# Graph attention in one launch: loads in two queues, another order on ScalarE and VectorE, four output pairs

## The chip, the core and the metric

One core of a Trainium2 chip. TensorE multiplies matrices (PE in the profile; PEld is its loading of weights), VectorE (DVE) and ScalarE (ACT) work elementwise and read the accumulators, GpSimd (POOL) works elementwise on SBUF alone, and SyncE (SP) issues transfers. The metric is the time of one execution on the device, in microseconds (us); lower is better.

## The reference, cut to what matters

`x` is 128 graphs of 128 tokens of 384 features in float32, `adj` a mask of 128 by 128 for each graph. There are six heads of 64 features.

```python
h = jnp.maximum(_layernorm(x, axis=-1), 0.0)
q, k, v = (heads(h @ W + b) for W, b in ((Wq, bq), (Wk, bk), (Wv, bv)))
scores = jnp.einsum('bhqd,bhkd->bhqk', q, k) / np.sqrt(64)
probs = jax.nn.softmax(scores + jnp.where(adj, 0.0, NEG)[:, None], axis=-1)
ctx = jnp.einsum('bhqk,bhkd->bhqd', probs, v)
return x + (merge(ctx) @ Wf + bf)
```

## The kernel before, in words

Every float32 operand of a large product is split in two float16 halves, high and low, and a product is the sum of three: high by high, low by high, high by low. The weights are first scaled by a power of two, which is taken from the largest row sum: `matrix_peak` (L512) takes each row's largest absolute value on VectorE, `with_bias` (L517) adds a sixteenth of the bias's, `sum_peak` (L711) sums over rows with a product by ones, and `scales` (L523) makes the power of two. `matrix_hi` (L417, ScalarE) and `matrix_lo` (L505, VectorE) then make the halves. The value bias goes through Wf once, in float32 (`bias_through`, L715: three products of 128 by 384), into a bias that GpSimd adds to the residual.

The work is a pipeline over graphs, written out by hand: each engine runs `slot(g)` for g = -2 to 125 in its own order, and in one slot each stage works on another graph. A slot of TensorE (L785) holds three chunks of projections (`chunk(k, c)`, k = g + 2; even k is Q, odd k is K, for a pair of graphs), in even slots the scores of both graphs of a pair (`score`, L743), the values of graph k, the output product of graph g - 8 (`project_out`) and the product of probabilities and values of graph g - 2 (`mix_values`). The accumulators are few: three banks take chunks, values and outputs in turn, so that TensorE waits for VectorE's low half of an earlier user before it writes: values(k) waits for the low half of chunk(k, 0), the next slot's first chunk for that of chunk(k, 2).

On ScalarE a slot (L459) is in this order: the norm of x (`normalise_x`), the high half of the exponentials of graph g - 1 (`high_half`), three chunks' high halves, the values' high half, and six exponentials of graph g. On VectorE (L606) it is: moments of x, the chunks' low halves with masking and row maxima of the scores between them, the low half of the exponentials (`low_half`: in an even slot after chunk 0, in an odd one at the end), the values' low half, the residual (`add_residual`) and the softmax quotient (`normalise`). GpSimd splits h and the context in halves, works out the factors of the norm, widens the mask and adds the bias to the residual.

SyncE's one queue carries all loads, stores and the three kinds of transposing transfers, called turns here: of h (`turn_h`, four slots ahead of its use), of the exponentials (`turn_p`) and of the context (`turn_c`). At the start it issues

```python
load_x(0)
load_w(0, Wq)
load_w(2, Wv)
load_w(3, Wf)
load_x(1)
load_w(1, Wk)
load_adj(0)
load_adj(1)
```

and then the slots. Outputs wait for their store in `y_out`, two pairs of graphs. At the end, after slot 125, the engines run the last graphs in an order written out line by line (SyncE L305 to L319, VectorE L686 to L707, TensorE L827 to L846).

## Time and profile before

| | |
|---|---|
| three runs | 956.80, 956.23, 958.29 us; median 956.80 |
| profiled execution | 954.29 us, span 952.5 us |
| busy | PE 916.9 us (96%), DVE 846.7 (89%), ACT 628.7 (66%), POOL 641.4 (67%) |
| mean granted TensorE clock | 0.998 of full speed |
| chain that ended last | PE 89%, ACT 4%, DVE 3%, DMA 2% of the span |
| queue of SyncE | 155.51 MB, 86.9% of 16 DMA engines' span |

The span runs from the first to the last instruction; the time of an execution has a little around it. Busy shares are means over the whole span: a start in which the pipeline fills, a long stretch of equal slots, and an end in which it runs empty. The views by stretch and by instruction further down tell these apart.

### The profile page before, as it was taken

How to read it: one execution, taken by the hardware profiler on the slowest of the kernel's cores; microseconds unless marked ns; L12 is line 12 of the kernel's file. 1: busy time of each engine (PE TensorE's matmuls, PEld its weight loads, DVE VectorE, ACT ScalarE, POOL GpSimd, SP SyncE). 2: the span in 40 equal slices, each digit the busy share in tenths (PEclk: the TensorE clock that was granted, in tenths of full speed). 3: DMA queues.
4: the chain of work that ended last, by engine and by line, in shares of the span. 5: the costliest groups of instructions: out<-in, count | busy, mean ns of one | idle time of the engine just before them, and what ended most of it. 6: DMA issues, size and time to landing. Idle time of an engine off the chain costs nothing.

```text
span 952.5 us, 27864 instructions
## 1 busy us (share of the span) xinstructions
PE 916.9 (96%) x10382; PEld 695.4 (73%) x10382; DVE 846.7 (89%) x1821; ACT 628.7 (66%) x1547; POOL 641.4 (67%) x1031
## 2 busy tenths in 40 slices
PE   4888999999999999999999999999999999999996
PEld 2566777777777777777777777777777777777773
DVE  6788999999999999999999999999999999999885
ACT  4566766766766766766666676676676676676661
POOL 3777667677677676776776766767767767677631
PEclk9999999999999999999999999999999999999999
DMA  6377898898999898989899999899989889898866
GB/s 181 65 145 133 154 192 147 174 190 162 163 182 162 171 187 161 168 180 161 173 174 179 164 166 185 159 165 188 164 160 189 161 166 186 166 156 189 144 132 169
DMA packets 460374, 157.48 MB, mean 165 GB/s; under 512 B 425888, under 2 KB 460192, under 8 KB 460240
## 3 DMA queue, kind: packets, MB, share of 16 engines
q1 hardware_dynamic: 459344, 155.51, 86.9%
q8 instruction: 82, 1.34, 0.6%
q14 instruction: 52, 0.43, 0.1%
q0 software_dynamic: 96, 0.20, 0.1%
q10 hardware_dynamic: 800, 0.00, 0.0%
HBM read 29.82 MB, written 25.17 MB: 58 GB/s over the span
## 4 chain that ended last, share of the span: by engine, by line
PE 89%; ACT 4%; DVE 3%; DMA 2%; issue 1%; SPq 1%; POOL 0%; POOLq 0%; DVEq 0%; ACTq 0%
PE ps_proj L221 74%; PE ps_scores L753 8%; PE ps_ctx L779 2%; PE ps_ctx L777 2%; PE ps_ctx L781 2%; ACT ps_scores L449 2%; DMA w_raw<-in_L_gnn_Wf_dram 1%; DVE masked L572 1%; ACT p_half L456 1%; DVE p_half L584 1%; ACT h_rows L426 1%; DVE neg_max L578 0%; PE ps_ctx L716 0%; DVE qk_lo L558 0%; ACT qk_hi L434 0%
## 5 line engine op out<-in xcount | busy, mean ns | idle before, releaser
L221 PE MATMUL ps_proj<-h_turned,w_hi 128*128 128x256 f16 x2304 | 386.6, 273 | 6.6 <-DVE qk_lo L558 2.9
L221 PE MATMUL ps_proj<-h_turned,w_lo 128*128 128x256 f16 x1152 | 314.9, 273 | 0.0
L221 PEld LDWEIGHTS ps_proj<-h_turned,w_hi 128*128 128x128 f16 x2304 | 217.0, 98 | 34.2 <-issue 8.1
L449 ACT ACTIVATE ps_scores<-masked,neg_max 128x128 f32<-128x128 f32 x768 | 233.1, 356 | 3.1 <-DVE neg_max L578 2.7
L434 ACT ACTIVATE qk_hi<-ps_proj,b_up 128x256 f16<-128x256 f32 x384 | 178.1, 468 | 74.7 <-PE ps_proj L221 66.1
L336 POOL CAST c_half<-context 128x384 f16<-128x384 f32 x127 | 64.9, 511 | 230.7 <-DVE context L602 230.7
L558 DVE SCALAR_TENSOR_TENSOR qk_lo<-ps_proj,b_up,qk_hi 128x256 f16<-128x256 f32 x384 | 178.1, 478 | 42.0 <-ACT qk_hi L434 41.8
L441 ACT ACTIVATE v_hi<-ps_proj 128x384 f16<-128x384 f32 x128 | 63.1, 493 | 213.7 <-PE ps_proj L221 213.7
L221 PE MATMUL ps_proj<-w_hi,h_turned 128*128 128x384 f16 x768 | 188.1, 327 | 4.8 <-DVE qk_lo L558 4.8
L221 PE MATMUL ps_proj<-w_hi,c_turned 128*128 128x384 f16 x768 | 187.3, 326 | 0.5 <-DMA c_turned<-c_half 0.5
L372 POOL TENSOR_TENSOR resid<-x_in,out_bias 128x384 f32<-128x384 f32 x124 | 123.9, 999 | 9.9
L572 DVE SCALAR_TENSOR_TENSOR masked<-ps_scores,consts,mask 128x768 f32<-128x768 f32 x128 | 129.0, 1008 | 0.3 <-PE ps_scores L753 0.3
L221 PE MATMUL ps_proj<-w_lo,h_turned 128*128 128x384 f16 x384 | 125.2, 326 | 0.0
L221 PE MATMUL ps_proj<-w_lo,c_turned 128*128 128x384 f16 x384 | 125.2, 326 | 0.0
L347 POOL TENSOR_TENSOR h_half<-h_rows,h_half 128x384 f16<-128x384 f32 x128 | 117.0, 914 | 10.3
L578 DVE TENSOR_REDUCE neg_max<-masked 128x6 f32<-128x768 f32 x128 | 121.3, 948 | 2.3
L221 PEld LDWEIGHTS ps_proj<-h_turned,w_lo 128*128 128x128 f16 x1152 | 113.0, 98 | 13.5
L338 POOL TENSOR_TENSOR c_half<-context,c_half 128x384 f16<-128x384 f32 x127 | 115.8, 912 | 10.2
L584 DVE TENSOR_TENSOR p_half<-ps_scores,p_half 128x768 f16<-128x768 f32 x128 | 121.2, 947 | 0.7 <-ACT p_half L456 0.7
L221 PEld LDWEIGHTS ps_proj<-w_hi,c_turned 128*128 128x128 f16 x768 | 74.7, 98 | 49.9 <-DVE y_out L594 0.8
L594 DVE SCALAR_TENSOR_TENSOR y_out<-ps_proj,consts,resid 128x384 f32<-128x384 f32 x128 | 78.3, 612 | 29.4 <-PE ps_proj L221 25.0
L221 PEld LDWEIGHTS ps_proj<-w_hi,h_turned 128*128 128x128 f16 x768 | 69.6, 98 | 47.2 <-DVE qk_lo L558 6.2
(62 smaller groups left out, 1615.2 us busy)
## 6 DMA issues: line engine op xcount, KB each, us to landing
x_in<-in_x_dram SPq DMA_DIRECT2D x64, 384.0 KB, 3.9
out_dram<-y_out SPq DMA_DIRECT2D x63, 384.0 KB, 3.4
adj_in<-in_adj_dram SPq DMA_DIRECT2D x64, 32.0 KB, 3.1
h_turned<-h_half SPq DMA_TRANSPOSE x128, 3.6
p_turned<-p_half SPq DMA_TRANSPOSE x128, 4.7
c_turned<-c_half SPq DMA_TRANSPOSE x128, 2.8
w_raw<-in_L_gnn_Wq_dram SPq DMA_DIRECT2D x1, 576.0 KB, 5.5
w_raw<-in_L_gnn_Wv_dram SPq DMA_DIRECT2D x1, 576.0 KB, 9.2
```

The lines of the kernel that those rows point to most:

```text
L221: last = nc.tensor.matmul(o, w, m, start=start and i == 0, stop=stop and i == len(pairs) - 1)
L338: nc.gpsimd.tensor_tensor(c_half[:, t % 2, 1, :], context[:, t % 2, :], c_half[:, t % 2, 0, :], ALU.subtract).then_inc(s_c_lo, 1)
L347: nc.gpsimd.tensor_tensor(h_half[:, i, 1, :], h_rows[:, i, :], h_half[:, i, 0, :], ALU.subtract).then_inc(s_h_lo, 1)
L372: nc.gpsimd.tensor_tensor(resid[:, place:place + H], x_in[:, (m // 2) % 2, m % 2, :], out_bias[:, :], ALU.add).then_inc(s_resid, 1)
L434: nc.scalar.activation(qk_hi[:, (k // 2) % 2, a, c, :], chunk_bank(k, c)[:, 0:PAIR], ACT.Identity, bias=b_up[:, a, c:c + 1]).then_inc(s_ch ...
L449: last = nc.scalar.activation(scores[g % 2][:, h // C, part], masked[:, g % 2, h // C, part], ACT.Exp, bias=neg_max[:, g % 2, h // C, h % ...
L558: nc.vector.scalar_tensor_tensor(qk_lo[:, parity, a, c, :], chunk_bank(k, c)[:, 0:PAIR], b_up[:, a, c:c + 1], qk_hi[:, parity, a, c, :], A ...
L572: nc.vector.scalar_tensor_tensor(masked[:, g % 2, :, :], scores[g % 2], score_scale, mask[:, g % 4, :].unsqueeze(1).broadcast_to([P, 2, C ...
L578: nc.vector.tensor_reduce(neg_max[:, g % 2, :, :], masked[:, g % 2, :, :].rearrange("p r (c k) -> p r c k", c=C), AX_X, ALU.max, negate=Tr ...
L584: nc.vector.tensor_tensor(p_half[:, p % 2, 1, :].rearrange("p (r n) -> p r n", r=2), scores[p % 2], p_half[:, p % 2, 0, :].rearrange("p (r ...
L594: nc.vector.scalar_tensor_tensor(y_out[:, pair, y % 2, :], out_bank(y)[:, 0:H], out_scale, resid[:, place:place + H], ALU.mult, ALU.add).t ...
L753: last = nc.tensor.matmul(scores[half][:, r, c * S:(c + 1) * S], q[rows, cur, 0, c, tok], kk[rows, cur, 1, c, tok], start=(i == 0), stop=( ...
```

## The change

- Loads: SyncE keeps x of the first pair, Wq and both adjacency pairs, then issues the first two turns of h and the third load of x. ScalarE waits for the first x and then issues Wv, the second x, Wk and Wf from its own queue.
- The bias product moves on TensorE from the start to behind values(0), and VectorE's use of it behind the values' low half of graph 0.
- The bias's share in the peak is added on TensorE by a second product (a matrix of sixteenths); `with_bias` goes. TensorE runs 12, 6 and 4 products of ones by ones around the first two peak sums, their result unused.
- ScalarE makes the high half of h for the first two graphs itself.
- ScalarE's slot: in an even slot the high half of the exponentials first, in an odd one behind the chunks; the norm behind chunk 0 in both. VectorE's even slot: the low half ahead of chunk 0.
- TensorE's two scores of a pair wait once, before the first, for the low half of the exponentials of graph g - 1; before, the first waited for that of g - 2 and the second for that of g - 1.
- `y_out` holds four pairs, with four store semaphores. At the end the last `turn_p` goes ahead of `turn_c(124)`, and VectorE takes the quotient of graph 126 ahead of the residual of graph 122.

```diff
@@ sync
             load_x(0)
             load_w(0, Wq)
-            load_w(2, Wv)
-            load_w(3, Wf)
-            load_x(1)
-            load_w(1, Wk)
             load_adj(0)
             load_adj(1)
+            turn_h(0)
+            turn_h(1)
+            done(sp, s_kept, 1)
+            load_x(2)
...
-            for g in range(FIRST, LAST + 1):
+            for g in range(FIRST + EARLY, LAST + 1):
                 slot(g)
...
             turn_p(B - 2)
+            turn_p(B - 1)
             turn_c(B - 4)
-            turn_p(B - 1)
             store((LATE + 1) // 2)
@@ scalar
+            act.wait_ge(s_x[0], 16)
+            load_w(2, Wv)
+            act.dma_start(x_in[:, 1, :, :], x_pair[1]).then_inc(s_x[1], 16)
+            load_w(1, Wk)
+            load_w(3, Wf)
...
+            def first_high(j):
+                done(act, s_h, j)
+                nc.scalar.activation(h_half[:, j, 0, :], h_rows[:, j, :], ACT.Copy).then_inc(s_h_hi, 1)
+
             def slot(g):
                 k = g + PROJ_AHEAD
+                if g % 2 == 0 and has(g - SPLIT_BEHIND):
+                    high_half(g - SPLIT_BEHIND)
+                chunk(k, 0)
                 if has(g + NORM_AHEAD):
                     normalise_x(g + NORM_AHEAD)
-                if has(g - SPLIT_BEHIND):
+                chunk(k, 1)
+                chunk(k, 2)
+                if g % 2 == 1 and has(g - SPLIT_BEHIND):
                     high_half(g - SPLIT_BEHIND)
-                for c in range(C):
-                    chunk(k, c)
                 v_high(k)
...
-            normalise_x(0)
-            normalise_x(1)
+            for j in range(2):
+                normalise_x(j)
+                first_high(j)
             act.wait_ge(s_bv, 16)
             nc.scalar.copy(bv_wide[:, :, :], b_raw[:, 2, :].unsqueeze(2).broadcast_to([P, C, P])).then_inc(s_bv_wide, 1)
+            matrix_hi(0)
             keep(0)
-            matrix_hi(0)
             keep(1)
+            matrix_hi(2)
             keep(2)
             keep(3)
-            matrix_hi(2)
+            normalise_x(2)
             chunk(0, 0)
-            normalise_x(2)
             chunk(0, 1)
+            matrix_hi(1)
             chunk(0, 2)
-            matrix_hi(1)
             v_high(0)
@@ vector
             def add_residual(y):
-                pair = (y // 2) % 2
+                pair = (y // 2) % Y_RING
                 done(dve, s_y, y)
                 resid_ready(dve, y)
-                landed(dve, s_store[pair], y // 4 - 1)
+                landed(dve, s_store[pair], y // (2 * Y_RING) - 1)
...
-                chunk(k, 0)
-                if has(m):
-                    moments_out(m)
                 if g % 2 == 0:
                     if has(g - SPLIT_BEHIND):
                         low_half(g - SPLIT_BEHIND)
+                    chunk(k, 0)
+                    if has(m):
+                        moments_out(m)
                     chunk(k, 1)
                     chunk(k, 2)
...
                 else:
+                    chunk(k, 0)
+                    if has(m):
+                        moments_out(m)
                     if has(g):
                         mask_scores(g)
...
-            for y in range(LATE + 2, LATE + 5):
+            for y in range(LATE + 2, LATE + 4):
                 add_residual(y)
             normalise(B - 2)
-            add_residual(LATE + 5)
+            for y in range(LATE + 4, LATE + 6):
+                add_residual(y)
             normalise(B - 1)
@@ tensor
+            def warm_up(times):
+                for _ in range(times):
+                    nc.tensor.matmul(ps_ctx[:, 0:P], ones[:, :], ones[:, :], start=True, stop=True)
...
                 if has(g) and g % 2 == 0:
+                    done(pe, s_chunk_lo[2], g + 1)
+                    done(pe, s_p_lo, g - 1)
                     score(g)
                     score(g + 1)
                 done(pe, s_chunk_lo[0], k)
                 values(k)
+                if k == 0:
+                    pe.wait_ge(s_weights[3], 16)
+                    pe.wait_ge(s_bv_wide, 1)
+                    for c in range(C):
+                        last = bias_through(c)
+                    last.then_inc(s_bvwf, 1)
...
-            pe.wait_ge(s_ones_w, 1)
+            pe.wait_ge(s_ones_w, 2)
+            warm_up(12)
             sum_peak(0)
-            pe.wait_ge(s_weights[3], 16)
-            pe.wait_ge(s_bv_wide, 1)
-            bias_through(0)
+            warm_up(6)
             sum_peak(2)
-            bias_through(1)
-            bias_through(2).then_inc(s_bvwf, 1)
+            warm_up(4)
```

The start of VectorE's program is reordered too: the peak of Wv goes ahead of the scaled bias of Wq, the scales of Wv and Wk ahead of the moments of pair 1 and of chunk(0, 0).

## Rows read from the trace of the kernel before

**Rows 1.** The page, part 1: busy us, share of the span, instructions.
```profile
PE 916.9 (96%) x10382; PEld 695.4 (73%) x10382; DVE 846.7 (89%) x1821; ACT 628.7 (66%) x1547; POOL 641.4 (67%) x1031
```

**Rows 2.** Busy time by stretches: from:to, length, engines, granted clock, DMA share, GB/s.
```profile
25.30:32.10 6.80, 6.25 (x36) 4.33 (x37) 3.73 (x13) 2.50 (x5) 5.50 (x11) 0.75 0.36 87
32.10:45.54 13.44, 10.86 (x112) 7.86 (x110) 10.60 (x26) 8.11 (x20) 10.49 (x18) 1.00 0.34 63
45.54:60.79 15.25, 11.80 (x144) 8.96 (x145) 12.48 (x26) 10.49 (x26) 10.53 (x15) 1.00 0.68 120
60.79:74.90 14.11, 11.81 (x145) 8.95 (x146) 11.81 (x27) 9.46 (x25) 11.89 (x19) 1.00 0.71 143
89.00:104.07 15.07, 14.39 (x162) 10.73 (x163) 13.41 (x29) 10.49 (x28) 9.93 (x16) 1.00 0.79 134
118.22:911.00 792.78, 792.78 (x9084) 606.35 (x9081) 725.76 (x1564) 542.54 (x1346) 553.68 (x889) 1.00 0.92 170
```

**Rows 3.** Timeline of ACT, slot 5: start us, us, instruction.
```profile
69.80 0.69 ACT L426 ACTIVATE h_rows<-x_in,shift,rstd 128x384 f32<-128x384 f32 x1
70.40 0.79 ACT L456 ACTIVATE p_half<-ps_scores 128x768 f16<-128x768 f32 x1
71.09 1.17 ACT L434 ACTIVATE qk_hi<-ps_proj,b_up 128x256 f16<-128x256 f32 x3
```

**Rows 4.** Timeline of DVE, slot 5; in brackets the idle time before, and its releaser.
```profile
71.58 0.48 DVE L558 SCALAR_TENSOR_TENSOR qk_lo<-ps_proj,b_up,qk_hi 128x256 f16<-128x256 f32 x1 [1.47 <-ACT qk_hi L434]
```

**Rows 5.** Timeline of PE, slot 5, the first product of values(7).
```profile
72.12 0.34 PE L221 MATMUL ps_proj<-w_hi,h_turned 128*128 128x384 f16 x1 [1.02 <-DVE qk_lo L558]
```

**Rows 6.** Timeline of DVE, the end, the residual of graph 122.
```profile
940.82 0.62 DVE L594 SCALAR_TENSOR_TENSOR y_out<-ps_proj,consts,resid 128x384 f32<-128x384 f32 x1 [4.41 <-DMA out_dram<-y_out]
```

**Rows 7.** Timeline of PE, the end, the first product of mix(127).
```profile
942.27 0.19 PE L777 MATMUL ps_ctx<-v_hi,p_turned 128*128 128x65 f16 x1 [3.14 <-DVE context L602]
```

**Rows 8.** Line 241 from 9 to 18 us, the turns of h: durations in ns, landing.
```profile
L241 SPq DMA_TRANSPOSE h_turned<-h_half x2: 2315/2572/2828, 9.2 to 12.7; - x2
...
DMA to landing us min/median/max: 5.1/6.0/7.0
```

**Rows 9.** Timeline of DVE, the start.
```profile
4.87 0.56 DVE L542 BATCH_NORM_STATS2 stats<-x_in 128x6 f32<-128x384 f32 x1 [4.87 <-DMA x_in<-in_x_dram]
...
19.95 0.48 DVE L558 SCALAR_TENSOR_TENSOR qk_lo<-ps_proj,b_up,qk_hi 128x256 f16<-128x256 f32 x1 [1.94 <-ACT qk_hi L434]
```

**Rows 10.** Timeline of ACT, the start (ACTq is its sequencer).
```profile
1.23 0.54 ACTq L410 DMA_DIRECT2D b_raw<-in_L_gnn_bk_dram  x1
1.80 1.28 ACT L426 ACT_TABLE_LOAD   x1 [1.80 <-issue]
```

**Rows 11.** Timeline of SP, the start.
```profile
3.48 1.09 SPq L232 DMA_DIRECT2D w_raw<-in_L_gnn_Wk_dram  x1
```

**Rows 12.** Timeline of PE, the start: bias product and chunk(1, 0).
```profile
14.28 2.91 PE L716 MATMUL ps_ctx<-w_raw,bv_wide 128*128 128x384 f32 x4
...
25.34 0.44 PE L221 MATMUL ps_proj<-h_turned,w_hi 128*128 128x256 f16 x2 [2.37 <-DVE w_lo L507]
```

**Rows 13.** Line 507, the weights' low halves: ns min/median/max, first and last start.
```profile
L507 DVE SCALAR_TENSOR_TENSOR w_lo<-w_raw,w_scale,w_hi x4: 1409/1409/1409, 12.2 to 55.2; 128x1152 f16<-128x1152 f32 x4
```

**Rows 14.** Timeline of DVE, a full pair, the low half of graph 65.
```profile
502.84 0.95 DVE L584 TENSOR_TENSOR p_half<-ps_scores,p_half 128x768 f16<-128x768 f32 x1
```

**Rows 15.** Timeline of PE, the same pair: scores of graphs 66 and 67.
```profile
503.24 0.23 PE L753 MATMUL ps_scores<-qk_hi 64*128 64x128 f16 x2
...
503.84 0.23 PE L753 MATMUL ps_scores<-qk_hi 64*128 64x128 f16 x2
```

**Rows 16.** Timeline of SP, the end.
```profile
934.08 1.64 SPq L251 DMA_TRANSPOSE c_turned<-c_half  x1
```

**Rows 17.** Line 258 from 930 to 945 us, the last turns of p.
```profile
DMA to landing us min/median/max: 3.8/4.1/4.4
```

**Rows 18.** Line 268, the last two stores.
```profile
L268 SPq DMA_DIRECT2D out_dram<-y_out x2: 344/344/344, 948.7 to 950.1; - x2
```

More of the change, by code:

```diff
@@ L39 @@
 C_RING = 6
+Y_RING = 4
 RING = 16
@@ L127, in gnn_kernel @@
         s_adj = [sem(f"s_adj{i}") for i in range(2)]
-        s_store = [sem(f"s_store{i}") for i in range(2)]
+        s_store = [sem(f"s_store{i}") for i in range(Y_RING)]
         s_exponent = sem("s_exponent")
@@ L263, in store @@
                 done(sp, s_out, 2 * n + 1)
-                sp.dma_start(out_pair[n], y_out[:, n % 2, :, :]).then_inc(s_store[n % 2], 16)
+                sp.dma_start(out_pair[n], y_out[:, n % Y_RING, :, :]).then_inc(s_store[n % Y_RING], 16)
             def store_one(y):
                 done(sp, s_out, y)
-                sp.dma_start(out[y], y_out[:, (y // 2) % 2, y % 2, :]).then_inc(s_store[(y // 2) % 2], 16)
+                place = (y // 2) % Y_RING
+                sp.dma_start(out[y], y_out[:, place, y % 2, :]).then_inc(s_store[place], 16)
             load_x(0)
             load_w(0, Wq)
-            load_w(2, Wv)
-            load_w(3, Wf)
-            load_x(1)
-            load_w(1, Wk)
             load_adj(0)
             load_adj(1)
+            turn_h(0)
+            turn_h(1)
+            done(sp, s_kept, 1)
+            load_x(2)
             def slot(g):
@@ L319, in _ @@
             store_one(B - 1)
-            sp.wait_ge(s_store[0], 16 * (B // 4))
-            sp.wait_ge(s_store[1], 16 * (B // 4 + 1))
+            for place in range(Y_RING - 1):
+                sp.wait_ge(s_store[place], 16 * (B // 2 // Y_RING))
+            sp.wait_ge(s_store[Y_RING - 1], 16 * (B // 2 // Y_RING + 1))
         @block.gpsimd
@@ L330, in _ @@
             nc.gpsimd.memset(ones[:, :], 1.0).then_inc(s_ones_w, 1)
+            nc.gpsimd.memset(sixteenths[:, :], 1.0 / 16).then_inc(s_ones_w, 1)
             nc.gpsimd.memset(v_hi[:, :, :, D:V1], 1.0).then_inc(s_ones, 1)
@@ L342, in split_h @@
                 i = j % 4
-                done(pool, s_h, j)
-                landed(pool, s_h_turned[i], j // 4 - 1)
-                nc.gpsimd.tensor_copy(h_half[:, i, 0, :], h_rows[:, i, :]).then_inc(s_h_hi, 1)
+                if j >= 2:
+                    done(pool, s_h, j)
+                    landed(pool, s_h_turned[i], j // 4 - 1)
+                    nc.gpsimd.tensor_copy(h_half[:, i, 0, :], h_rows[:, i, :]).then_inc(s_h_hi, 1)
                 done(pool, s_h_hi, j)
@@ L510, in matrix_lo, with matrix_peak @@
                                                ALU.subtract).then_inc(s_w_lo[i], 1)
[L512 removed]
+            def matrix_peak(i):
                 dve.wait_ge(s_weights[i], 16)
[L514 to L521 removed]
+                nc.vector.tensor_reduce(peak[:, i:i + 1], w_raw[:, i, :, :].rearrange("p c n -> p (c n)"), AX_X, ALU.max,
+                                        apply_absolute_value=True).then_inc(s_peak[i], 1)
             def scales(i, step):
@@ L640, in _ @@
             moments_out(1)
-            matrix_peak(0, w_peak[:, 0:1], s_w_peak)
+            matrix_peak(0)
             dve.wait_ge(s_bqk, 32)
@@ L644, in _ @@
                                     apply_absolute_value=True).then_inc(s_b_peak, 1)
-            with_bias(0)
             scales(0, 0)
+            matrix_peak(2)
             up_bias(0)
-            matrix_peak(2, peak[:, 2:3], s_peak[2])
             matrix_lo(0)
+            scales(2, 1)
             moments(2)
             moments_out(2)
-            scales(2, 1)
-            matrix_peak(1, w_peak[:, 1:2], s_w_peak)
-            with_bias(1)
+            matrix_peak(1)
             matrix_lo(2)
+            scales(1, 2)
             chunk(0, 0)
-            scales(1, 2)
             up_bias(1)
@@ L665, in _ @@
             matrix_lo(1)
+            v_low(0)
             dve.wait_ge(s_bvwf, 1)
@@ L672, in _ @@
             slot(FIRST + EARLY + 1)
-            matrix_peak(3, peak[:, 3:4], s_peak[3])
+            matrix_peak(3)
             dve.wait_ge(s_consts, 1)
@@ L712, in sum_peak @@
                 pe.wait_ge(s_peak[i], 1)
-                nc.tensor.matmul(peak_sum[i], ones[:, :], peak[:, i:i + 1], start=True, stop=True).then_inc(s_peak_sum[i], 1)
+                last = nc.tensor.matmul(peak_sum[i], ones[:, :], peak[:, i:i + 1], start=True, stop=i >= 2)
+                if i < 2:
+                    pe.wait_ge(s_b_peak, 1)
+                    last = nc.tensor.matmul(peak_sum[i], sixteenths[:, :], b_peak[:, i:i + 1], start=False, stop=True)
+                last.then_inc(s_peak_sum[i], 1)
+            def warm_up(times):
+                for _ in range(times):
+                    nc.tensor.matmul(ps_ctx[:, 0:P], ones[:, :], ones[:, :], start=True, stop=True)
             def bias_through(c):
@@ L744, in score @@
                 cur, half = (g // 2) % 2, g % 2
-                if half == 0:
-                    done(pe, s_chunk_lo[2], g + 1)
-                done(pe, s_p_lo, g - 2)
                 tok = slice(half * S, (half + 1) * S)
```

20 lines of the change are left out of this document (7 added, 13 removed).

## The prediction

> **What bounds the kernel now.** I read the page's busy lines first: TensorE is busy 96% of the span [rows 1]. An average hides stages, so next came the busy time by stretches, cut where the first product of an even slot starts [rows 2]. From 118.22 to 911.00 us TensorE is busy 792.78 of 792.78 us. That stretch is 56 pairs of slots at 14.15 us, and no edit takes a product out of it. Whatever can be gained lies outside: before 104 us and after 924.
>
> The two pairs of slots from 60.79 to 89.00 last 14.1 us each (one row stands for both), as long as a full pair, though they run no output products yet: TensorE and VectorE work 11.81 us of it, ScalarE 9.46 [rows 2]. No engine is full, so a loop of waits sets the pace. ScalarE's timeline over one odd slot shows it: after the exponentials the norm (0.69) and the high half of the exponentials (0.79), and only then, at 71.09, the three chunks, the first of which TensorE finished well before [rows 3]. VectorE idles 1.47 us for that first chunk [rows 4]; TensorE idles 1.02 us for VectorE's half of it [rows 5].
>
> The end is another chain. VectorE stands 4.41 us on a store before the residual of graph 122, and the context of graph 126 is queued behind it [rows 6]; TensorE waits 3.14 us for that context [rows 7].
>
> **The change part by part.** The sum is against the profiled execution: 952.5 us of span, 954.29 us in all. The median of the runs, 956.8, lies 2.5 us higher; differences are carried over to it.
>
> *Start, to the first product of slot 0 (32.10 us).* SyncE's queue holds x, three weights, x, Wk, two adjacency pairs, and then the turns of h. The first two turns, issued at 9.2 and 12.7, need 7.0 and 5.1 us to land [rows 8]: the loads ahead of them are in the way. The change leaves x, Wq and the adjacency there and sends Wv, x, Wk, Wf from ScalarE once x has landed, at 4.9 [rows 9]. That costs ScalarE four issues, between its own 0.54 us and the 1.09 of SyncE's dearest load [rows 10, 11]; I take 0.5, its own, 2.0 in all. The table load (1.28 us, right behind the two issues that stand there now [rows 10]) would follow, so the first norm starts near 8.2. With two norms (0.69 [rows 3]), two first halves (0.5, from 0.79 for twice the width) and the bias copy, ScalarE reaches the high half of Wq near 10.9 and its low half ends near 13.7, as today: VectorE's shorter way to the scale (the bias now enters the peak on TensorE) is hidden.
>
> The gain comes later on VectorE: it idles 1.94 us before its first chunk, at 19.95 [rows 9], because the bias product holds TensorE to 17.2 (2.91 us for two thirds of it [rows 12]) and the second turn lands at 17.8. After the change the chunks' products start near 15 and the bias product stands behind values(0), where TensorE today idles 2.37 us, to 25.34, for the low half of Wk [rows 12]. That half then ends near 23.0, 2.2 us sooner. The same 2.2 us reach the moments of graph 3, worked out just ahead of it, and with them the fourth turn of h. ScalarE now takes chunk(1,0) ahead of the norm of graph 4, so values(1) starts near 26.6 and is no longer last; the fourth turn is, landing near 29.0. Slot 0 starts near 29.1: −3.0 us. Bounds: −1.0 if each issue on ScalarE takes 1.09; −4.0 if that turn is no later than the chunks.
>
> The products of ones (22, in float32, 128 columns) have no row. Two products of 384 columns (four instructions) take 2.91 us [rows 12], so one of these costs between nothing and 1.46; a third of the width puts it near 0.5, and the first twelve between 3.3 and 9.3 us on the clock. The Wq peak is ready near 8.2 and its scale is wanted by ScalarE at 10.9: hidden, with over 0.5 us to spare. As to the clock: from 25.30 to 32.10 it averages 0.75 after the 2.37 us idle [rows 2, 12], that is 1.2 GHz for half of it. If it stays at 2.4 now, that is some 1.7 us on chunk(1,0) and (1,1); but the fourth turn is later than either, so I book zero, with 0 to −1.7 as bounds.
>
> *Slots 0 to 3 (28.69 us, two rows of 13.44 and 15.25 [rows 2]).* In each odd slot 0.69 + 0.79 us of ScalarE leave the way of the first chunk [rows 3]. Against it: the low half of Wf (1.41 us, as each of the four [rows 13]) stands in slot 2 ahead of VectorE's chunks, and both scores now wait for the low half before them. I work out slot starts at 34.9, 41.1, 48.7, 55.8: −2.0, between 0 and −3.0.
>
> *The pairs at 60.79 and 74.90.* Odd slot: exponentials end, chunk 0.35 later, VectorE's half of it 0.5 later; so VectorE's string starts some 1.4 us sooner. Even slot: the high half goes ahead of the chunk and the norm behind it, so VectorE takes the low half straight after the moments (it then ends within 0.5 us of the time the scores want it). What is then late is VectorE itself, nearly without gaps: 11.81 us of work [rows 2] and some 0.8 of short waits give 12.6. Two pairs save 1.5 each: −3.0, between 0 (the loop finds another way round) and −4.6 (VectorE's bare work). The pair at 89.00 has output products; TensorE's idle 0.68 us there [rows 2] shrinks to about 0.4: −0.3.
>
> *Full pairs.* This is where it could cost. Today score(66) starts at 503.24 and score(67) at 503.84, the second released by the low half that runs 502.84 to 503.79 [rows 14, 15]. Now the first score too waits for it. Queued behind that wait on TensorE is all that is left of the slot, values first, and ScalarE's v half waits for those. But the low half moves: ScalarE's high half loses the norm ahead of it (0.69 [rows 3]), VectorE takes the low half before the chunk and two short ones, and the odd slot's string ahead of it begins 0.4 sooner. I get an end at 502.9, 0.3 us before it is wanted: 0. Bounds: 0, or 0.6 us a pair if it ended as today. The one weak place.
>
> *End.* With four output pairs the residual of graph 122 no longer waits for the store of 118 and 119, the context of 126 follows its product at once, and the last turn of p goes ahead of a turn of c that took SyncE from 934.08 to 935.72 [rows 16]. The turn of p starts near 934.7 and lands near 938.5 (3.8 us, the faster of two there [rows 17]); the turn of c behind it lands near 939.5. Context of 126 at 938.5; mix(127) at 939.0 instead of 942.27; out(124) waits for its turn to 939.6, and the last three turns of c lag the products by some tenths. The last store issues near 946.9 instead of 950.1 [rows 18]: −3.2, between −1.5 (turns land a microsecond later) and −4.4 (the whole stall).
>
> **Sum.** −3.0 −2.0 −3.0 −0.3 + 0 − 3.2 = −11.5: 954.3 becomes 942.8, and the median 956.8 becomes 945.3.
>
> **A rule of the skill.** The rows say that the first turn waits behind loads of its own queue [rows 8]. The Trainium skill, page "DMA: Bandwidth & Descriptors", section "Issuing engines are not separate DMA queues", says that transfers of all issuing engines share the same 16 DMA engines and that a second issuer saves only the issue time. By that, the same bytes would hold the turns back from another queue; that case is priced below. No run here yet shows two loading queues.
>
> **Rivals.**
> *The turns collide with the loads all the same.* For it: behind four other loads the issue of Wk takes twice as long as ScalarE's [rows 10, 11]. Against: nothing but transfers of another issuer would stand ahead of a turn. The second turn then lands near 17, chunks start 2 us late, the scale of Wk and all behind it by about 1: slot 0 at 30.1, time 946.5. With ScalarE's issues at their dear bound too, 947.5.
> *The pace before the output products stays.* A wait of similar length replaces the one removed, for instance the new score wait or the turn of p. For it: the loop crosses four engines. Against: VectorE's 1.47 us has one releaser. Slots 0 to 3 and the two pairs give nothing: start and end alone, −6.2, 950.6.
> *More.* VectorE's pairs fall to its 11.81 us of work and slots 0 to 3 to −3.0: 942.
> *Slower: the pair wait opens a gap in every full pair.* Its place is the first score of an even slot. If the low half still ended at 503.79, each of 59 pairs would lose 0.6 us: 35 us less the 11.5, 980. It decides from an end 0.3 us later than I work out; 0.2 us of stall a pair eats the whole gain.
>
> **How the numbers follow.** Forecast as summed, 0.52; collision 0.12; pace stays 0.20; more 0.08; slower 0.08. The likeliest gives 945.3. The range reaches to 940.5 (past "more", by the end's bound) and to 952.0 (past "pace stays", by the end's smaller gain), and leaves out the gap and the corners. A measurement tells about 0.2%, 1.9 us, from no change. Faster takes all cases but the last, less a corner where two bounds meet: 0.89. Same, from that corner and a gap of 0.2 us a pair: 0.04. Slower: 0.07.
>
> **What would show it.** Start: turns 1 and 2 landing before 16, VectorE's 1.94 us gone, slot 0 near 29. Loop: pairs near 12.6 us where they were 14.11, VectorE without the 1.47 us. Full pairs: TensorE without idle time, at 14.15. End: no 4.41 us on a store, and some 3 us less from 924.5 on. A TensorE gap released by the low half before the scores in full pairs would make the prediction wrong, and so would pairs of 14.1 before 104 us.

## The result: 941.3 us, 1.6% below before

The changed kernel takes 941.34 us (median of four runs, 940.67 to 941.95), the kernel before, run beside it, 957.21 (956.23 to 958.29). The ratio is 0.9838, with a 95% interval of 0.9826 to 0.985. The profiled execution took 940.88 us, its span is 939.1 us, its mean granted clock 0.996. The forecast was 945.3 us.

The two profiled executions differ by 13.4 us, where the sum said 11.5. The medians differ by 15.9, because the execution profiled before lay 2.9 us under the median of the runs beside the changed kernel and the one after only 0.5. So of the 4.0 us between forecast and result 1.9 are the sum's; the other 2.0 come from the carry-over, which took 2.5 us (956.8 less 954.29) where the changed kernel shows 0.5.

| stage, in the profiled executions | before | after | predicted | measured |
|---|---|---|---|---|
| to the first product of slot 0 | 32.10 | 32.20 | -3.0 | +0.1 |
| slots 0 to 3 | 28.69 | 26.13 | -2.0 | -2.6 |
| the two pairs without outputs | 28.21 | 24.59 | -3.0 | -3.6 |
| first pair with outputs | 15.07 | 14.55 | -0.3 | -0.5 |
| full pairs, to the scores of graph 126 | 820.45 | 814.86 | 0 | -5.6 |
| from there to the end of the span | 27.97 | 26.75 | -3.2 | -1.2 |

A total near the forecast hides two steps that were wrong by 3 and by 5.6 us, in opposite directions; that the total came so close is luck.

**Busy lines and stretches after.** The page, part 1:

```profile
PE 916.1 (98%) x10430; PEld 702.0 (75%) x10430; DVE 844.4 (90%) x1819; ACT 632.8 (67%) x1549; POOL 641.5 (68%) x1030
```

The work is what it was [rows 1]; the span around it is shorter. Busy time by stretches (from:to, length, PE, PEld, DVE, ACT, POOL, granted clock, DMA share, GB/s):

```profile
7.60:14.30 6.70, 4.01 (x32) 3.48 (x30) 4.39 (x12) 5.51 (x10) 1.96 (x3) 1.00 1.09 335
14.40:21.10 6.70, 4.76 (x24) 3.60 (x25) 3.38 (x7) 3.54 (x6) 2.73 (x4) 0.50 0.49 122
21.30:32.20 10.90, 8.85 (x60) 5.85 (x59) 8.12 (x27) 5.01 (x9) 6.15 (x10) 1.00 0.25 56
...
58.33:71.13 12.80, 11.70 (x144) 8.97 (x145) 12.20 (x27) 10.03 (x27) 11.38 (x19) 1.00 0.86 151
71.13:82.92 11.79, 11.29 (x144) 9.05 (x145) 11.19 (x27) 9.10 (x23) 9.55 (x16) 1.00 0.97 176
82.92:97.47 14.55, 14.28 (x162) 10.74 (x163) 13.73 (x30) 10.51 (x28) 11.10 (x18) 1.00 0.79 141
111.52:898.19 786.67, 786.67 (x9079) 605.64 (x9076) 724.06 (x1561) 544.85 (x1344) 554.06 (x889) 1.00 0.91 171
```

Read it against [rows 2]. The pairs that lasted 14.1 us with 11.81 of VectorE's work last 12.80 and 11.79. In the start TensorE runs 6.7 us at 0.50, the lower level of its clock. And 56 full pairs, busy 786.67 of 786.67 us, take 14.048 us each, though TensorE was never idle before either: the kernel before took 792.16 us for the same 56 pairs:

```profile
118.22:910.38 792.16, 792.16 (x9078) 605.78 (x9075) 725.18 (x1562) 541.95 (x1344) 553.68 (x889) 1.00 0.92 170
```

**The loop after.** ScalarE's timeline in slot 5 (start us, us, instruction):

```profile
65.05 1.82 ACT L462 ACTIVATE ps_scores<-masked,neg_max 128x128 f32<-128x128 f32 x6
66.81 0.46 ACT L447 ACTIVATE qk_hi<-ps_proj,b_up 128x256 f16<-128x256 f32 x1
67.17 0.70 ACT L439 ACTIVATE h_rows<-x_in,shift,rstd 128x384 f32<-128x384 f32 x1
67.77 0.86 ACT L447 ACTIVATE qk_hi<-ps_proj,b_up 128x256 f16<-128x256 f32 x2
68.53 0.80 ACT L469 ACTIVATE p_half<-ps_scores 128x768 f16<-128x768 f32 x1
```

The first chunk now follows the exponentials at once; norm and high half, ahead of it in [rows 3], come later. VectorE's half of it (in brackets the idle time before) starts 0.50 us after ScalarE's, and the 1.47 us of [rows 4] are 0.18:

```profile
67.31 0.48 DVE L573 SCALAR_TENSOR_TENSOR qk_lo<-ps_proj,b_up,qk_hi 128x256 f16<-128x256 f32 x1 [0.18 <-ACT qk_hi L447]
```

### The profile page after: what moved, and what is told of

It reads as the page before. It is cut to its first block, busy times and chain, and to the rows that moved or that the text cites. A ratio compares the mean times of both kernels' runs of the same rounds, so it can differ in the third digit from the quotient of the medians.

```text
span 939.1 us, 27955 instructions
## 1 busy us (share of the span) xinstructions
PE 916.1 (98%) x10430; PEld 702.0 (75%) x10430; DVE 844.4 (90%) x1819; ACT 632.8 (67%) x1549; POOL 641.5 (68%) x1030
## 4 chain that ended last, share of the span: by engine, by line
PE 90%; DVE 3%; DMA 2%; ACT 2%; SPq 1%; issue 1%; POOL 1%; ACTq 0%; DVEq 0%; POOLq 0%
PE ps_proj L221 76%; PE ps_scores L775 7%; PE ps_ctx L799 2%; PE ps_ctx L801 2%; PE ps_ctx L803 2%; DMA h_turned<-h_half 1%; DVE masked L587 1%; ACT ps_scores L462 1%; DVE p_half L599 1%; DMA p_turned<-p_half 1%; DVE neg_max L593 0%; DMA x_in<-in_x_dram 0%; DMA c_turned<-c_half 0%; SPq L251 0%; DVE qk_lo L573 0%
## 5 line engine op out<-in xcount | busy, mean ns | idle before, releaser
L447 ACT ACTIVATE qk_hi<-ps_proj,b_up 128x256 f16<-128x256 f32 x384 | 181.8, 475 | 111.9 <-PE ps_proj L221 111.7
L573 DVE SCALAR_TENSOR_TENSOR qk_lo<-ps_proj,b_up,qk_hi 128x256 f16<-128x256 f32 x384 | 183.4, 479 | 19.4 <-ACT qk_hi L447 17.9
L221 PEld LDWEIGHTS ps_proj<-h_turned,w_lo 128*128 128x128 f16 x1152 | 113.0, 98 | 13.5
L469 ACT ACTIVATE p_half<-ps_scores 128x768 f16<-128x768 f32 x128 | 103.3, 807 | 2.1
```

The costliest lines, as they stand in the source:

```text
L221: last = nc.tensor.matmul(o, w, m, start=start and i == 0, stop=stop and i == len(pairs) - 1)
L447: nc.scalar.activation(qk_hi[:, (k // 2) % 2, a, c, :], chunk_bank(k, c)[:, 0:PAIR], ACT.Identity, bias=b_up[:, a, c:c + 1]).then_inc(s_ch ...
L469: nc.scalar.activation(p_half[:, p % 2, 0, :].rearrange("p (r n) -> p r n", r=2), scores[p % 2], ACT.Copy).then_inc(s_p_hi, 1)
L573: nc.vector.scalar_tensor_tensor(qk_lo[:, parity, a, c, :], chunk_bank(k, c)[:, 0:PAIR], b_up[:, a, c:c + 1], qk_hi[:, parity, a, c, :], A ...
```

## The experiments

Where no range is given, a time is that of one execution, and every stage is read from one trace. Equal code shows how much such numbers vary by themselves: the four executions of the changed kernel lie within 1.3 us and those of e9 within 3.7. Five kernels with the changed kernel's start (itself, e1, e6, e7, e11) reach slot 0 at 31.73 to 32.54; seven with its end (itself, e1, e4, e5, e8, e10, e12) take 26.75 to 28.93 us from score(126) on.

**e1, two waits again.** In the changed kernel:

```diff
                     done(pe, s_chunk_lo[2], g + 1)
-                    done(pe, s_p_lo, g - 1)
+                    done(pe, s_p_lo, g - 2)
                     score(g)
+                    done(pe, s_p_lo, g - 1)
                     score(g + 1)
```

> The changed kernel with the two waits put back: score(g) waits for the low half of graph g - 2, score(g + 1) for that of g - 1. In the kernel before, the second score starts 0.058 us after that low half ends in every full pair and 0.600 us after the first score (in the changed kernel 0.513). Theory (the low half was late, and TensorE's busy time hid it): with the low half early, as here, the wait is over before TensorE reaches it, the two scores stay 0.513 apart, a full pair lasts 14.05 us and the time is that of the changed kernel, 940.9 to 941.3. Rival (a wait between two scores costs TensorE 0.09 us even when it is met): 0.600 apart, 14.14 us a pair, about 946.

Four executions: 941.14 us (940.43 to 943.96), before 957.14, ratio 0.984 (0.9821 to 0.9859). The full pair lasts 14.047 us, as in the changed kernel. TensorE's timeline of e1, first products of the two scores of a pair:

```profile
493.99 0.23 PE L775 MATMUL ps_scores<-qk_hi 64*128 64x128 f16 x2
...
494.50 0.22 PE L775 MATMUL ps_scores<-qk_hi 64*128 64x128 f16 x2
```

The scores start 0.51 us apart with the wait between them; in [rows 15] they are 0.60 apart. An additional wait that is already satisfied costs nothing here: what cost was the late low half.

**e2, one wait without the new order.** In the kernel before:

```diff
                 if half == 0:
                     done(pe, s_chunk_lo[2], g + 1)
-                done(pe, s_p_lo, g - 2)
+                if g >= B - 2:
+                    done(pe, s_p_lo, g - 2)
+                elif half == 0:
+                    done(pe, s_p_lo, g - 1)
```

> The kernel before, with one edit: both scores of a pair wait, ahead of the first, for the low half of graph g - 1. Theory (the low half, in its old place, ends 0.54 us after the first score starts): the first score now starts 0.06 after it, some 0.6 us later than today; the 0.09 between the scores goes, a full pair lasts about 14.65 us, and the time is 982 (between 976 and 988). Rival (VectorE's string starts from TensorE's chunks and comes forward with them, or the loop absorbs it): within 2 us of the kernel before, or faster by 5 if one wait a pair is a gain by itself.

993.31 us; a full pair lasts 14.739 us. TensorE's timeline in a full pair:

```profile
524.19 0.23 PE L756 MATMUL ps_scores<-qk_hi 64*128 64x128 f16 x2 [0.62 <-DVE p_half L584]
```

VectorE's, the same pair:

```profile
523.09 0.95 DVE L584 TENSOR_TENSOR p_half<-ps_scores,p_half 128x768 f16<-128x768 f32 x1
```

The low half ends at 524.04, the scores follow at 524.19 after 0.62 us of idle time. The slower rival's mechanism is real, and its price of 0.6 us a pair holds: 0.59 (14.739 against 14.146). The time lies above the 976 to 988 expected, because the span is 39.0 us longer than before and only 33.9 of that are in the full pairs; 5.1 are in the other stages. Without the moved low half, the change's one wait costs 36 us.

**e3, only the order of ScalarE and VectorE.** In the kernel before (ScalarE's part; VectorE's even slot takes the low half ahead of chunk 0 likewise):

```diff
+                if g % 2 == 0 and has(g - SPLIT_BEHIND):
+                    high_half(g - SPLIT_BEHIND)
+                chunk(k, 0)
                 if has(g + NORM_AHEAD):
                     normalise_x(g + NORM_AHEAD)
-                if has(g - SPLIT_BEHIND):
+                chunk(k, 1)
+                chunk(k, 2)
+                if g % 2 == 1 and has(g - SPLIT_BEHIND):
                     high_half(g - SPLIT_BEHIND)
```

> The kernel before, with only the order by parity on ScalarE and VectorE; loads, bias product, two waits, two output pairs and the end as before. Theory (the order alone shortens the loop and brings the low half forward): the pairs from slot 4 and slot 6 last 12.8 and 11.8 us in place of 14.1, slots 0 to 3 lose 2.5 us, full pairs last 14.05 in place of 14.15; 12 us less in all, 942 by the profiled execution's 954.3. Rival (full pairs gain from the single wait): full pairs stay at 14.15, 948.

Four executions: 943.71 us (942.47 to 944.88), ratio 0.9858 (0.984 to 0.9877): 13.4 us of the gain from this part alone. Its stretches, the two pairs without outputs and the 56 full pairs:

```profile
57.28:70.84 13.56, 11.70 (x145) 8.87 (x145) 13.00 (x30) 10.91 (x29) 12.19 (x19) 1.00 0.85 150
70.84:84.28 13.44, 12.95 (x144) 9.97 (x145) 10.67 (x24) 8.48 (x20) 8.83 (x15) 0.87 0.70 150
112.64:899.25 786.61, 786.61 (x9078) 605.62 (x9075) 723.89 (x1561) 543.57 (x1344) 554.12 (x889) 1.00 0.92 171
```

The full pairs are as short as the changed kernel's, with the two waits and two output pairs of before. The pairs without outputs miss what I expected, 12.8 and 11.8 us. TensorE's timeline of e3 shows a turn of h that landed late between them:

```profile
70.84 0.46 PE L221 MATMUL ps_proj<-h_turned,w_hi 128*128 128x256 f16 x2 [1.50 <-DMA h_turned<-h_half]
```

Behind this wait the clock is at 1.2 GHz from 71.01 to 74.42. So the order alone brings 1.2 of the 3.6 us that the changed kernel gains in these two pairs (27.0 us here). The kernels that have the rest of the change too take 24.6 to 26.0; which part of the rest brings that turn forward no run shows.

Its slot 0 starts at 30.92, earlier than the changed kernel's 32.20: the rest of the change made the start no better. Its first chunk starts later (18.04 against 16.34), but it and all up to slot 0 run at 2.4 GHz.

**e4, e5, e8: the start.** e4 takes the 22 products of ones out of the changed kernel. e5 has more of them, so that TensorE stays at work until the second turn lands:

```diff
             sum_peak(0)
-            warm_up(6)
+            warm_up(13)
             sum_peak(2)
-            warm_up(4)
+            warm_up(16)
```

e8 has 10 and 10 and takes Wk ahead as well: its sum of peaks stands behind chunk(0, 0), the moments of graph 3 ahead of that chunk, and both engines split Wk one chunk sooner:

```diff
@@ scalar
             chunk(0, 0)
-            chunk(0, 1)
             matrix_hi(1)
+            chunk(0, 1)
+            normalise_x(3)
             chunk(0, 2)
             v_high(0)
-            normalise_x(3)
@@ vector
             scales(1, 2)
+            moments(3)
+            moments_out(3)
             chunk(0, 0)
...
             chunk(0, 1)
-            chunk(0, 2)
-            moments(3)
-            moments_out(3)
             matrix_lo(1)
+            chunk(0, 2)
```

> The changed kernel without the 22 products of ones. In the changed kernel the granted clock rises at 7.5 us and is back at 1.2 GHz from 14.4 to 21.2, over the first chunks, after TensorE stood idle 1.84 and 2.89 us. Theory (the clock is lost again before the first chunk, so the products buy nothing): slot 0 starts at 32.2 us plus or minus 0.3 and the time is the same, 940.5 to 941.5. Rival (they still bring the clock back sooner): the first chunks stay at 1.2 GHz for longer, the scale of Wk comes up to 1 us later, 942.

> The changed kernel with 13 products of ones in place of 6, and 16 in place of 4, so that TensorE has work until the second turn of h lands. Theory (the start gained nothing because the clock fell to 1.2 GHz from 14.4 to 21.2 us, over chunk(0,0) to chunk(0,1) and the sum for the scale of Wk): the clock stays at 2.4 GHz, the sum comes at 18.5 in place of 20.1, everything that hangs on the scale of Wk 2.2 to 2.5 us sooner, slot 0 at 29.7 to 30.0 in place of 32.2, the span 2.3 us shorter. Rival (the second turn's landing at 16.25 holds the start): the chunks run fast, but slot 0 stays within 0.5 us of 32.2.

> The changed kernel with another start: 10 products of ones before and 10 behind the sum for Wv, the sum for the scale of Wk behind chunk(0,0) in place of chunk(0,1), the moments of graph 3 right behind that scale, and on ScalarE the high half of Wk and the norm of graph 3 ahead of later chunks. Theory (slot 0 is held by the fourth turn of h, whose moments stand behind the scale of Wk, and that scale by the slow chunks): the clock stays at 2.4 GHz, the scale of Wk is there near 18.5 to 19.5, the fourth turn lands near 26.5 in place of 32.1, slot 0 starts at 26 to 28, and the span is 4 to 6 us shorter than the changed kernel's 939.1, less what the end varies by (1 to 2 us). Rival (the start is bound by the loads and by VectorE's own work): slot 0 stays at 30 or later.

e4: 941.87 us, slot 0 at 31.49, 0.7 sooner than in the changed kernel, so these 22 products bought nothing: without them the clock rises at 19.71, with them it has fallen by then and rises at 21.19. e5: 942.04 us, slot 0 at 31.14. e8, four executions: 939.72 us (938.53 to 940.72), ratio 0.9821 (0.9803 to 0.9839), slot 0 at 28.26. The stretch in which the changed kernel runs at 0.50, in e5:

```profile
14.40:21.10 6.70, 6.57 (x59) 5.84 (x57) 5.26 (x15) 4.02 (x7) 2.74 (x4) 1.00 0.45 106
```

and in e8:

```profile
14.40:21.10 6.70, 5.19 (x45) 4.12 (x44) 6.06 (x18) 5.33 (x8) 3.49 (x6) 1.00 0.47 121
```

Both keep 2.4 GHz, from 9.25 and 8.88 us on. In e5 that alone brings 1.1 us, less than the 2.2 to 2.5 expected, but its trace has another delay. ScalarE's issues of Wk and Wf took 1.08 and 1.37 us (0.49 and 0.71 in the changed kernel), the first norm starts at 9.51 instead of 8.37, and the turns of h go out later:

```profile
L241 SPq DMA_TRANSPOSE h_turned<-h_half x2: 1267/1300/1332, 11.8 to 13.2; - x2
...
DMA to landing us min/median/max: 4.4/4.7/5.1
```

The second lands at 17.54, and the first chunk starts at 17.63 instead of 16.34. From there to slot 0 e5 takes 13.5 us, the five kernels with the changed kernel's start 15.4 to 15.9: at 2.4 GHz this stretch is some 2 us shorter, close to what I expected. With Wk's path moved too, in e8, it is 11.7 and slot 0 comes 3.9 sooner, just past the 26 to 28 expected. TensorE's timeline of e8 shows what slot 0 waits for now:

```profile
28.26 0.38 PE L221 MATMUL ps_proj<-h_turned,w_hi 128*128 128x256 f16 x2 [0.24 <-DVE qk_lo L573]
```

The fourth turn, which releases slot 0 in the changed kernel, had landed at 26.30. The medians of e8 and of the changed kernel come from different batches, and their ratios' intervals overlap; that the start is 3.9 us shorter is in the trace, and e8's end gives 1.0 back (27.75 us).

**e10, the loads in SyncE's queue again.** In the changed kernel:

```diff
@@ sync
             load_w(0, Wq)
+            load_w(2, Wv)
+            load_w(3, Wf)
+            load_x(1)
+            load_w(1, Wk)
@@ scalar
-            act.wait_ge(s_x[0], 16)
-            load_w(2, Wv)
-            act.dma_start(x_in[:, 1, :, :], x_pair[1]).then_inc(s_x[1], 16)
-            load_w(1, Wk)
-            load_w(3, Wf)
```

> The changed kernel with Wv, Wf, x and Wk back in SyncE's queue, in the old order ahead of the turns. Theory (the turns share the DMA engines with the loads from either queue, and ScalarE's issues and late table load cost what the own queue gains): the first norm starts at 6.9 in place of 8.4, the second turn lands near 16.9 in place of 16.25, slot 0 within 0.7 us of 32.2. Rival (the second queue is what lets the turns land): the second turn lands at 17.8 or later and slot 0 starts at 33.5 or later.

941.69 us; slot 0 at 32.97, 0.77 us later, just past the 0.7 expected and short of the rival's 33.5. The turns' issues (durations in ns, first and last start, us to landing) in e10:

```profile
L241 SPq DMA_TRANSPOSE h_turned<-h_half x2: 2696/2742/2787, 9.6 to 12.3; - x2
...
DMA to landing us min/median/max: 4.6/5.7/6.8
```

and in the changed kernel:

```profile
L241 SPq DMA_TRANSPOSE h_turned<-h_half x2: 1273/1302/1332, 10.7 to 12.0; - x2
...
DMA to landing us min/median/max: 4.2/4.6/4.9
```

The own queue halves the issue (2.74 us to 1.30), and the first turn lands at 15.56 instead of 16.35, the second at 16.25 instead of 16.97. But e7, with the changed kernel's start, has them at 16.28 and 16.95 and slot 0 at 32.54, so what the own queue is worth beyond the issue is hardly clear of what equal starts vary by.

**e6, e7, e11: the end.** e6 puts the last turn of p behind `turn_c(124)` again. e7 gives `c_half` four places instead of two, with `turn_c(126)` and `turn_c(127)` ahead of the stores of graphs 120 to 123. e11 goes back to two output pairs:

```diff
@@ e6
-            turn_p(B - 1)
             turn_c(B - 4)
+            turn_p(B - 1)
@@ e7
-        c_half = sb("c_half", [P, 2, 2, H], F16)
+        c_half = sb("c_half", [P, 4, 2, H], F16)
@@ e11
-Y_RING = 4
+Y_RING = 2
```

> The changed kernel with the last turn of p back behind the turn of c of graph 124. From score(126) to the end the changed kernel takes 26.75 us, the kernel before 27.97. Theory (the end is held by c_half's two places: GpSimd starts graph 126 only when the turn of 124 has landed, at 927.12, 1.4 us after its context was there): the turn of c lands near 925.8, graph 126 is split from 925.8 on, but the last product of probabilities waits for the turn of p until 927.8; the end takes 26.5 to 27.5. Rival (moving the turn of p is what shortened the end): 28.0 or more.

> The changed kernel with four places in c_half in place of two, and at the end the turns of c of graphs 126 and 127 ahead of the stores of 120 to 123. Theory (c_half's two places and the stores in the queue ahead of the turn hold the end): GpSimd splits graph 126 right after its context, the turn of 126 lands near 930.7 in place of 932.8, from score(126) to the end 25.0 us in place of 26.75, the span 1.7 us shorter. Rival (the turns wait for SyncE's issue time alone): 26.3 or more.

> The changed kernel with two pairs of outputs in place of four. Theory (the quotient of graph 126 now stands ahead of the residual that waits for a store, so that the wait holds nothing that is late): from score(126) to the end 26.7 to 27.5 us, the time within 0.7 us of the changed kernel. Rival (four pairs are what shortened the end): the end takes 29 or more, 3 us slower.

e6: 941.13 us, end 27.43, as expected; equal ends vary by more, so that edit is worth at most 0.7 us. GpSimd splits graph 126 at 925.36, right behind its context, but the turn of it lands 21.2 us after score(126), in the changed kernel 20.5. e11: 943.18 us, end 29.31, where I had expected at most 27.5. VectorE's timeline of e11:

```profile
928.52 1.14 DVE L609 SCALAR_TENSOR_TENSOR y_out<-ps_proj,consts,resid 128x384 f32<-128x384 f32 x2 [2.98 <-DMA out_dram<-y_out]
```

The stall of [rows 6] is back, so the four pairs are what removed it. The end is 2.6 us longer than the changed kernel's: the last two output products start 0.9 later, and they take 2.00 and 2.97 us instead of 1.62 and 1.63, with the clock at 1.2 GHz from 934.67 on. e7: 943.28 us, end 28.35, against an expected 25.0. The place was not the limit. Turns of c from 924 us on in e7:

```profile
L251 SPq DMA_TRANSPOSE c_turned<-c_half x4: 1282/1398/1509, 924.8 to 929.8; - x4
...
DMA to landing us min/median/max: 3.1/3.8/5.0
```

and TensorE's timeline of e7:

```profile
932.20 0.60 PE L221 MATMUL ps_proj<-w_hi,c_turned 128*128 128x384 f16 x2 [2.48 <-DMA c_turned<-c_half]
```

GpSimd split the context at once, but the turn issued at 927.07 needed 5.0 us, with two more right behind it. That those two delayed it isn't shown: in e5, e8 and e12, whose end is the changed kernel's, the same turn took 4.8 to 4.9. TensorE waited 2.48 us, its clock fell, and the next output product took 2.85 us instead of 1.63. My theory fell.

**e9, e12: e8 and more.** Both add to e8 a small activation ahead of ScalarE's loads, so that the table load comes early, and issue Wf later: e9 two copies of x earlier in ScalarE's program than e12 (the issue starts at 9.49 there, at 15.24 in e12), with eight products of ones in the tail too. In e12:

```diff
+            act.wait_ge(s_exponent, 1)
+            nc.scalar.activation(table[:, :], exponent[:, :], ACT.Relu)
             act.wait_ge(s_x[0], 16)
...
-            load_w(3, Wf)
...
             keep(2)
             keep(3)
+            load_w(3, Wf)
```

> The same start, and three edits more: ScalarE loads its table ahead of its wait for x, Wf is issued behind the first two weights' high halves have begun, and at the end TensorE runs three and five products of ones between the last output products (none of whose results is used). Theory (the table load delays the first norm by 1.3 us; Wf takes the DMA engines while the first turns run; the clock falls in some executions in the last gaps and then costs about 2 us): first norm at 7.1, second turn landing near 14, slot 0 at 25 to 27, clock at 2.4 GHz to the end, the end from score(126) no longer than 27 us; 934 to 937. Rival (what is left is VectorE's start): as the run before within 0.7 us.

> The start of the run that reached slot 0 at 28.3, with ScalarE's table loaded ahead of its wait for x and Wf issued behind the copies of x, near 17 us, when both first turns have landed. Theory (a turn shares the DMA engines with whatever load is in flight from the other queue: beside Wf issued at 9.5 the first turn took 8.6 us and landed with it): with only Wk left beside them the first two turns, issued near 9.1 and 10.4, land by 14.0 and 14.7, chunk(0,0) starts near 14.8 in place of 16.6, slot 0 at 27.0 to 28.0; 0.5 to 1.5 us shorter to slot 0, 938 to 940 in all. Rival (the turns' own writing is slow at that point whatever else runs): the second turn lands at 16 or later and slot 0 stays at 28.3 or more.

e9, four executions: 943.68 us (940.99 to 944.67), ratio 0.9853 (0.9829 to 0.9878); slot 0 at 31.54, where I had expected 25 to 27. e12, five executions: 938.70 us (936.84 to 940.04), ratio 0.9822 (0.9803 to 0.9842); slot 0 at 28.75, not within the 27.0 to 28.0 expected. The first two turns in e9:

```profile
L242 SPq DMA_TRANSPOSE h_turned<-h_half x2: 1332/1354/1376, 9.1 to 10.5; - x2
...
DMA to landing us min/median/max: 7.8/8.2/8.6
```

and in e12:

```profile
L242 SPq DMA_TRANSPOSE h_turned<-h_half x2: 1332/1342/1353, 9.1 to 10.5; - x2
...
DMA to landing us min/median/max: 5.4/5.8/6.2
```

Both issue the first turn 1.6 us sooner than the changed kernel. In e9 it lands at 17.66, 0.04 before Wf, which was issued after it. In e12 Wf is out of the way, and it lands at 15.23, 0.7 after Wk. Sooner issues, hardly sooner landings: e12's second turn is at 15.91, not 14.7, which is nearer to the rival's 16 than to the theory. e9 has e8's ones, yet its clock falls at 18.42, in a wait of 3.08 us for the second turn. The ones in its tail did not help either: the clock fell at 933.19, and its end of 30.65 us is the longest of all. e12 is no better than e8 within their intervals; of the two it has the lowest median.

## Why the prediction was right in sum, and two steps wrong

**The start failed: +0.1 instead of -3.0.** What stood in ScalarE's program came as booked: the first norm at 8.37 (8.2 predicted), the low half of Wq done at 13.81 (13.7). The turns did not: the first landed at 15.56, but the second only at 16.25, past my 16, and chunk(0, 0) starts at 16.34, not near 15. TensorE's timeline after, the sum for Wv's scale and chunk(0, 0):

```profile
12.07 0.38 PE L730 MATMUL ps_scores<-peak,ones 128*128 128x1 f32 x2 [1.84 <-DVE peak L535]
...
16.34 0.37 PE L221 MATMUL ps_proj<-h_turned,w_hi 128*128 128x256 f16 x1 [2.89 <-DMA h_turned<-h_half]
```

Behind the wait of 1.84 us, and within the one of 2.89, the clock falls: it is at 1.2 GHz from 14.36 to 21.19. chunk(0, 0) takes 2.08 us instead of 1.14 in e5, the sum for Wk's scale ends near 21, and VectorE waits for it:

```profile
21.02 0.16 DVE L541 TENSOR_SCALAR size<-ps_scores 128x1 f32<-128x1 f32 x1 [3.25 <-PE ps_scores L733]
```

So VectorE's 1.94 us [rows 9] became 3.25 in another place. The moments of graph 3 stand behind that scale, the fourth turn behind them, and slot 0 behind the turn, in TensorE's timeline:

```profile
32.20 0.27 PE L221 MATMUL ps_proj<-h_turned,w_hi 128*128 128x256 f16 x1 [1.48 <-DMA h_turned<-h_half]
```

Two terms failed. The second turn made chunk(0, 0) 1.3 us late. And of the clock I wrote "so I book zero, with 0 to −1.7 as bounds": I had counted only a gain on chunks of slot -1, but the cost fell on the chain to Wk's scale. From chunk(0, 0) to slot 0 I had reckoned 14.1 us; it takes 15.9, and at 2.4 GHz, in e5, 13.5. The 1.3 and 1.8 us are the lost 3.1.

The rival of the collision named the first part. In every kernel the first turn lands close to the last load then in flight in either queue: in the changed kernel 0.8 us after Wf (14.77), in e5 and e8 0.8, in e12 0.7, in e10 0.6, in e9 0.04 before. At the start e9 and e12 differ only in Wf's place: with Wf in flight beside the turns the first of them landed at 17.66, without it at 15.23. The Trainium skill, page "DMA: Bandwidth & Descriptors", section "Issuing engines are not separate DMA queues", says that transfers of all issuers share the same 16 DMA engines and that a second issuer saves only the time of the issue. The trace agrees: the second queue took 1.4 us off an issue (2.74 us in e10, 1.30 after), and the turns still landed behind the loads.

**Slots 0 to 3 and the early pairs were right:** -2.6 and -3.6 us against -2.0 and -3.0, by the mechanism named: the first chunk follows the exponentials. The order alone has -2.3 and -1.2 (e3), so a part of the early pairs' gain hangs on the rest of the change, by a way that I had not named. The second pair fell to 11.79, not 12.6; VectorE's work in it is 11.19 us, below the 11.81 that I took for its floor. A small new wait is in them, behind the turn of p, in TensorE's timeline:

```profile
70.29 0.20 PE L799 MATMUL ps_ctx<-v_hi,p_turned 128*128 128x65 f16 x1 [0.71 <-DMA p_turned<-p_half]
```

**Full pairs: mis-sized, 0 instead of -5.6.** I had the low half's move right in direction, and put its end at 0.3 us before the scores. In the changed kernel it ends 0.41 before in the pair shown here (median of all pairs 0.52), in VectorE's timeline:

```profile
492.49 0.93 DVE L599 TENSOR_TENSOR p_half<-ps_scores,p_half 128x768 f16<-128x768 f32 x1
```

But from a TensorE that is busy 792.78 of 792.78 us I concluded that "Whatever can be gained lies outside". The timeline before, in the pair of [rows 15], shows otherwise:

```profile
503.64 0.22 PE L753 MATMUL ps_scores<-qk_hi,qk_lo 64*128 64x128 f16 x2
503.70 0.22 PE L753 MATMUL ps_scores<-qk_lo,qk_hi 64*128 64x128 f16 x2
```

Starts follow one another by 0.06 us while each record lasts 0.22, so records overlap. score(67) starts 0.14 after the last of these, at 503.84, 0.05 after the low half has ended: a stall of nearly 0.1 us that no idle time shows, in a stage of 58 pairs. After:

```profile
493.83 0.23 PE L775 MATMUL ps_scores<-qk_hi 64*128 64x128 f16 x2
...
494.34 0.22 PE L775 MATMUL ps_scores<-qk_hi 64*128 64x128 f16 x2
```

0.51 us apart instead of 0.60 (means over all full pairs 0.513 and 0.600). e1 shows that the late low half was the cause, not the wait between, and e3 that the order alone removes it. A gain was missing from the bounds of this step: they should have reached 58 times 0.09, some 5 us, below zero. That is most of the 5.6.

**End: right mechanism, -1.2 instead of -3.2.** The store wait is gone (e11 brings it back). What is late next I had not named: GpSimd waits to split the context of 126 for a turn of c, because `c_half` has two places. GpSimd's timeline after:

```profile
927.24 0.50 POOL L339 CAST c_half<-context 128x384 f16<-128x384 f32 x1 [2.50 <-DMA c_turned<-c_half]
```

and TensorE waits in the last products, for the same turns:

```profile
929.72 0.32 PE L221 MATMUL ps_proj<-w_hi,c_turned 128*128 128x384 f16 x1 [0.85 <-DMA c_turned<-c_half]
...
932.95 0.32 PE L221 MATMUL ps_proj<-w_hi,c_turned 128*128 128x384 f16 x1 [1.60 <-DMA c_turned<-c_half]
```

I had these turns "lag the products by some tenths"; TensorE waits 0.85 and 1.60 us for them. e6 and e7, which both let GpSimd split graph 126 sooner, show that the wait then moves to the transfers themselves. The kernels with equal ends show what else is in it. Where the store behind `turn_c(124)` lands in 3.0 to 3.1 us and the clock stays up, the end takes 26.75 to 26.95 us (changed kernel, e1, e4, e10). Where that store takes 4.8 and the clock stays up, 27.7 (e8, e12); where the store takes 4.7 and the clock falls, 28.93 (e5). So slow transfers cost some 0.9 us here and the clock another 1.2. Why they are slower in some kernels stays open, and with it what would make the end shorter.

One rival's time was added up wrongly: "More" comes to 942.7 by its own terms, not 942. Nothing hangs on it.

## What to carry to other kernels

An engine that is busy all the time may still stall: compare starts of successive instructions at the hand-over between engines, not idle time, and give a step that moves a late producer a bound below zero. When a transfer sits behind loads, count when the last byte of all queues lands before promising an earlier landing from a second queue. Idle time in one stage can lower TensorE's clock in the next (here, around waits of 1.84 and 2.89 us, to 1.2 GHz for 6.8 us): price the chain that runs behind the idle time at the lower level too.

## What was not expected of the hardware

- The first transposing transfer landed between 0.04 us before and 0.8 us after the last load then in flight, whichever queue that load was in. Issued 1.6 us sooner than in the changed kernel, it landed 0.3 us sooner (e12) or 2.1 later (e9).
- The turn of c of graph 125, at the same point of the end, needed 3.3 us in the changed kernel and 4.8 to 5.0 in e5, e7, e8 and e12.
- TensorE's granted clock fell near the end in e2, e3, e5, e7, e9 and e11, not in the changed kernel nor in e1, e4, e6, e8, e10 and e12; an output product group then took 2.85 us (e7) or 2.97 (e11) instead of 1.63. Similar waits did not decide it: near the end it fell around one of 2.35 us (e5) and 2.48 (e7), and stayed up over 2.42 (e8) and 2.66 (e12).
